# Graph convolution on one core: the second filter layer and the placing matmuls in 32-column parts of TensorE, with the tiled stages next to each other

## What was changed

`m2` is issued as four matmuls of 32 output rows (32 weight columns) each, where it was one of 128, and `place_tiles` likewise: 64 and 16 matmul instructions of a group in place of 16 and 4. `m2` now runs in one piece. The order on TensorE in a step becomes m2(s), m1(s+2), sum_tiles(s-2), place_tiles(s-3), so that all but m1 use the same four-column-part tiling. The tile sums move to the first-layer bank pair of the other parity, which makes them wait for the first activation of group s+1; the placing, the copy ahead of it and the addition to the aggregate each come one step later or more, with four buffers for `place` and `own_sel`, and one more step at the end. On VectorE the two clamps, the selection work and the addition to the aggregate stand ahead of the filter's maximum; on ScalarE the copy comes after the first layer's logarithm.

```diff
-            def m2(g, k, h, halves, tiles=(0, 1)):
+            def m2(g, k, halves):
                 b = k % 2
-                if h == 0:
-                    pe.wait_ge(a1_ready, g + 1)
-                    pe.wait_ge(bias_laid, g + 1)
-                for j in tiles:
-                    for kf in range(KF):
-                        e0 = h * GE + kf * HE + j * P
-                        last = nc.tensor.matmul(u2[b][:, h, j * F:(j + 1) * F], a1[:, b, e0:e0 + P],
-                                                m2_sb[:, kf, :], start=False, stop=(kf == KF - 1),
-                                                skip_group_check=True)
-                if 1 in tiles and (h == 1 or halves):
-                    last.then_inc(m2_done, 1)
+                pe.wait_ge(a1_ready, g + 1)
+                pe.wait_ge(bias_laid, g + 1)
+                for h in range(2):
+                    for j in range(2):
+                        for kf in range(KF):
+                            e0 = h * GE + kf * HE + j * P
+                            for c in range(0, P, TWIN):
+                                last = nc.tensor.matmul(u2[b][c:c + TWIN, h, j * F:(j + 1) * F],
+                                                        a1[:, b, e0 + c:e0 + c + TWIN], m2_sb[:, kf, :], start=False,
+                                                        stop=(kf == KF - 1), skip_group_check=True)
+                    if h == 1 or halves:
+                        last.then_inc(m2_done, 1)
...
             def m1(...)
-                if positive(g - 3):
-                    pe.wait_ge(agg_added, g - 3)
+                added = g - 5 if fits else g - 4
+                if positive(added):
+                    pe.wait_ge(agg_added, added)
+                if fits and positive(g - 4):
+                    pe.wait_ge(tiles_copied, g - 4)
...
             def sum_tiles(...)
+                if tail:
+                    pe.wait_ge(tiles_copied, g - 1)
                 if u1_busy:
-                    pe.wait_ge(a1_ready, g + 3)
+                    pe.wait_ge(a1_ready, g + 4)
                 pe.wait_ge(sel_ready, g + 1)
                 for j in range(TILES):
-                    last = nc.tensor.matmul(tile_sum[b][j * TWIN:(j + 1) * TWIN, :], own_sel[:, b, j, :],
+                    last = nc.tensor.matmul(tile_sum[(k + 1) % 2][j * TWIN:(j + 1) * TWIN, :], own_sel[:, k, j, :],
                                             msg[:, k, j * F:(j + 1) * F], start=True, stop=True, skip_group_check=True)
...
             def place_tiles(...)
                 for h in range(KF):
-                    last = nc.tensor.matmul(win_sum[b][:, h, :], tiles_sb[:, b, h * P:(h + 1) * P], place[:, b, :],
-                                            start=True, stop=True, skip_group_check=True)
+                    for f in range(0, P, TWIN):
+                        last = nc.tensor.matmul(win_sum[b][f:f + TWIN, h, :], tiles_sb[:, b, h * P + f:h * P + f + TWIN],
+                                                place[:, k, :], start=True, stop=True, skip_group_check=True)
...
             def step(s, k, fits, q):                       # TensorE
-                if mid:
-                    m2(s, k, 0, halves)
-                if end and fits:
-                    sum_tiles(s - 2, k2, messages, u1_busy=mid)
-                if mid:
-                    m2(s, k, 1, halves, (0,))
-                if end and fits:
-                    place_tiles(s - 2, k2)
-                if mid:
-                    m2(s, k, 1, halves, (1,))
-                if not edge or s + 2 < NG:
-                    m1(s + 2, (k + 2) % UNROLL, q + (k + 2) // UNROLL)
+                if not edge or s < NG:
+                    m2(s, k, halves=edge and s == NG - 1)
+                if not edge or s + 2 < NG:
+                    m1(s + 2, (k + 2) % UNROLL, q + (k + 2) // UNROLL, fits)
+                if end and fits:
+                    sum_tiles(s - 2, k2, messages, busy, tail)
+                if fits and (not edge or 0 <= s - 3 < NG):
+                    place_tiles(s - 3, (k - 3) % UNROLL, tail)
...
             def step(s, k, fits):                          # ScalarE
                     ln2(s - 1, k - 1)
-                if fits and (not edge or 0 <= s - 2 < NG):
-                    copy_tiles(s - 2, k - 2)
                 if not edge or s + 1 < NG:
                     ln1(s + 1, k + 1)
+                if fits and (not edge or 0 <= s - 3 < NG):
+                    copy_tiles(s - 3, k - 3)
...
             def step(s, k, fits, q):                       # VectorE
-                if mid and fits:
-                    match_own(s - 1, (k - 1) % UNROLL)
                 if mid:
                     clamp2(s - 1, k - 1)
                 if mid and fits:
+                    match_own(s - 1, (k - 1) % UNROLL)
+                if not edge or s + 1 < NG:
+                    clamp1(s + 1, k + 1)
+                if mid and fits:
                     place_own(s - 1, (k - 1) % UNROLL)
                     weigh_own(s - 1, (k - 1) % UNROLL)
-                if not edge or s + 1 < NG:
-                    clamp1(s + 1, k + 1)
+                if add:
+                    add_own(s - 4, win_sum[k % 2], start)
                 if mid:
                     filt(s - 1, k - 1)
-                if end and fits:
-                    add_own(s - 2, win_sum[k % 2], start)
```

More of the change, by code:

```diff
@@ L123, in gnn_resnorm_kernel @@
         tile_off = sb("tile_off", [P, NG])
-        place = sb("place", [P, 2, WIN])
-        own_sel = sb("own_sel", [P, 2, TILES, TWIN])
+        place = sb("place", [P, 4, WIN])
+        own_sel = sb("own_sel", [P, 4, TILES, TWIN])
         tiles_sb = sb("tiles_sb", [P, 2, F])
@@ L403, in copy_tiles @@
                     act.wait_ge(win_done, g - 1)
-                nc.scalar.activation(tiles_sb[:, b, :], tile_sum[b], ACT.Copy).then_inc(tiles_copied, 1)
+                nc.scalar.activation(tiles_sb[:, b, :], tile_sum[(k + 1) % 2], ACT.Copy).then_inc(tiles_copied, 1)
             def step(s, k, fits):
@@ L441, in edges @@
                 if fits:
-                    copy_tiles(NG - 2, NG - 2)
+                    copy_tiles(NG - 3, NG - 3)
                 for half in range(2):
@@ L445, in edges @@
                 if fits:
+                    copy_tiles(NG - 2, NG - 2)
                     copy_tiles(NG - 1, NG - 1)
@@ L513, in h1, with m1 @@
                 last.then_inc(h1_done, 1)
-            def m1(g, k, c):
+            def m1(g, k, c, fits=True):
                 b = k % 2
                 pe.wait_ge(att_loaded[k // 2], c * 16 + 16)
-                if positive(g - 3):
-                    pe.wait_ge(agg_added, g - 3)
+                added = g - 5 if fits else g - 4
[3 more added lines that the diff above has]
+                    pe.wait_ge(tiles_copied, g - 4)
                 for h in range(KF):
@@ L544, in sum_tiles @@
-            def sum_tiles(g, k, messages, u1_busy):
-                b = k % 2
+                pe.wait_ge(a1_ready, g + 1)
[10 more added lines that the diff above has]
+                        last.then_inc(m2_done, 1)
@@ L547, in sum_tiles @@
+            def sum_tiles(g, k, messages, u1_busy, tail):
                 pe.wait_ge(msg_ready, messages)
+                if tail:
+                    pe.wait_ge(tiles_copied, g - 1)
                 if u1_busy:
-                    pe.wait_ge(a1_ready, g + 3)
+                    pe.wait_ge(a1_ready, g + 4)
                 pe.wait_ge(sel_ready, g + 1)
                 for j in range(TILES):
-                    last = nc.tensor.matmul(tile_sum[b][j * TWIN:(j + 1) * TWIN, :], own_sel[:, b, j, :],
+                    last = nc.tensor.matmul(tile_sum[(k + 1) % 2][j * TWIN:(j + 1) * TWIN, :], own_sel[:, k, j, :],
@@ L553, in sum_tiles, with place_tiles @@
                                             msg[:, k, j * F:(j + 1) * F], start=True, stop=True, skip_group_check=True)
                 last.then_inc(msg_read, 1)
-            def place_tiles(g, k):
+            def place_tiles(g, k, tail):
                 b = k % 2
+                if tail:
+                    pe.wait_ge(agg_added, g - 1)
                 pe.wait_ge(tiles_copied, g + 1)
@@ L569, in window @@
                     for j in range(TILES):
-                        last = nc.tensor.matmul(win_sum[k % 2][:, h, :], msg[:, k, j * F + h * P:j * F + (h + 1) * P],
+                        last = nc.tensor.matmul(win_sum[(k + 1) % 2][:, h, :],
+                                                msg[:, k, j * F + h * P:j * F + (h + 1) * P],
                                                 sel[:, k % 2, j, :], start=(j == 0), stop=(j == TILES - 1))
@@ L594, in step @@
                 edge = isinstance(s, int)
-                mid = not edge or s < NG
                 end = not edge or 0 <= s - 2 < NG
-                halves = edge and s == NG - 1
                 messages = s if edge and s - 2 == NG - 1 else s - 1
-                k2 = (k - 2) % UNROLL
```

(60 more changed lines are left out.)

## What the kernel has to compute

```python
h1 = h @ aw_W + aw_b
C = 0.5 * (jnp.cos(edge_weight * (PI / CUTOFF)) + 1.0)
Wf = ssp(ssp(edge_attr @ m1_W + m1_b) @ m2_W + m2_b)      # ssp = softplus - log 2
Wf = Wf * C[:, None]
msg = h1[src] * Wf
agg = jax.ops.segment_sum(msg, dst, num_segments=n_nodes)
out = ssp(agg @ o1_W + o1_b) @ o2_W + o2_b
x = layernorm(x + out)
```

## Where the time went without the edit

| what | value |
|---|---|
| time, median of 3 runs | 727.63 us (727.33 to 730.45) |
| time of the profiled execution | 729.44 us |
| its span | 727.6 us |
| granted TensorE clock, mean share of full speed | 0.983 |
| TensorE matmul busy | 692.1 us (95%) |
| TensorE weight load busy (overlaps) | 487.8 us (67%) |
| VectorE busy | 633.1 us (87%) |
| ScalarE busy | 601.5 us (83%) |
| GpSimd busy | 529.8 us (73%) |

### Profiler output for the unedited kernel

How to read it: one execution, slowest core, us unless ns; L and a number is a source line. 1 busy time by engine, 2 the same in 40 slices (tenths; PEclk the granted TensorE clock), 3 DMA queues, 4 the chain that set the end, 5 groups by cost and what they waited for, 6 DMA issues and landing times.

```text
span 727.6 us, 13587 instructions
## 1 busy us (share of the span) xinstructions
PE 692.1 (95%) x4015; PEld 487.8 (67%) x4016; DVE 633.1 (87%) x1095; ACT 601.5 (83%) x691; POOL 529.8 (73%) x554
## 2 busy tenths in 40 slices
PE   6999999999999999999999999999999999985892
PEld 5776766677777677677776677777677677752572
DVE  5479989999999999999999999999999999982685
ACT  2189989999999999999999999999999999970474
POOL 3088888888888888888888888888888888889000
PEclk9999999999999999999999999999999999996997
DMA  8634384334343434343433434343434333320012
GB/s 282 214 107 118 107 284 134 115 105 118 102 115 104 119 101 119 104 115 103 120 104 112 115 107 116 101 116 105 117 101 120 104 115 105 105 87 10 21 59 97
DMA packets 40758, 83.80 MB, mean 115 GB/s; under 512 B 8228, under 2 KB 19647, under 8 KB 40743
## 3 DMA queue, kind: packets, MB, share of 16 engines
q0 software_dynamic: 19968, 54.55, 26.1%
q1 hardware_dynamic: 20775, 29.07, 13.1%
HBM read 77.11 MB, written 6.48 MB: 115 GB/s over the span
## 4 chain that ended last, share of the span: by engine, by line
POOL 59%; issue 23%; PE 7%; DMA 3%; DVE 3%; POOLq 2%; ACT 1%; SPq 1%; ACTq 0%; DVEq 0%
POOL msg L334 55%; POOL idx_now L321 4%; PE psum L664 3%; DMA msg<-h_table,idx_now 2%; PE psum L676 2%; PE psum L511 2%; DMA xT_sb<-in_xT 1%; POOLq L321 1%; DVE a L940 0%; POOLq L330 0%; DVE stats L955 0%; ACT z L482 0%; DVE e L932 0%; POOLq L342 0%; ACT e L460 0%
## 5 line engine op out<-in xcount | busy, mean ns | idle before, releaser
L334 POOL DMA_INDIRECT msg<-h_table,idx_now x416 | 473.5, 1138 | 112.2 <-issue 95.7
L538 PE MATMUL psum<-m_sb,a 128*128 128x256 f32 x1664 | 436.5, 395 | 2.1 <-ACT psum L389 1.2
L538 PEld LDWEIGHTS psum<-m_sb,a 128*128 128x128 f32 x1664 | 291.3, 190 | 105.9 <-issue 43.7
L396 ACT ACTIVATE e<-e,half_one 128x1024 f32<-128x1024 f32 (+1 forms) x105 | 119.8, 1142 | 51.4 <-DVE e L777 51.4
L786 DVE SCALAR_TENSOR_TENSOR e<-psum,e 128x1024 f32<-128x1024 f32 (+1 forms) x105 | 127.5, 1214 | 26.9 <-ACT e L396 26.1
L794 DVE TENSOR_TENSOR msg<-e,msg 128x1024 f32<-128x1024 f32 (+1 forms) x105 | 127.1, 1210 | 4.5 <-DMA msg<-h_table,idx_now 4.4
L758 DVE SCALAR_TENSOR_TENSOR a<-psum,e 128x1024 f32<-128x1024 f32 x104 | 126.6, 1217 | 1.3 <-ACT e L375 1.2
L375 ACT ACTIVATE e<-e,half_one 128x1024 f32<-128x1024 f32 x104 | 118.3, 1138 | 5.6 <-DVE e L750 5.6
L524 PE MATMUL psum<-att,m_sb 64*128 64x256 f32 x832 | 117.7, 402 | 0.0
L370 ACT ACTIVATE e<-psum 128x1024 f32<-128x1024 f32 x104 | 106.5, 1024 | 12.5 <-PE psum L524 11.2
L389 ACT ACTIVATE psum<-m_bias 128x1024 f32<-128x1024 f32 x104 | 106.9, 1028 | 3.7 <-PE psum L638 3.5
(11 more groups left out here) (71 smaller groups left out, 333.1 us busy)
## 6 DMA issues: line engine op xcount, KB each, us to landing
att<-in_attrT SPq DMA_DIRECT2D x52, 256.0 KB
msg<-h_table,idx_now POOLq DMA_INDIRECT x416
z<-in_x SPq DMA_DIRECT2D x1, 3200.0 KB, 15.2
h_table<-h_sb SPq DMA_DIRECT2D x12, 256.0 KB, 3.2
out<-z SPq DMA_DIRECT2D x5, 512.0 KB
xT_sb<-in_xT SPq DMA_DIRECT2D x1, 1152.0 KB, 9.8
xT_sb<-in_xT SPq DMA_DIRECT2D x2, 512.0 KB, 6.0
xT_sb<-in_xT SPq DMA_DIRECT2D x1, 1024.0 KB, 7.4
```

Source lines behind the costliest of these rows:

```text
L334: pool.indirect_dma_start(msg[:, k, j * F:(j + 1) * F], None, h1_table, bass.IndirectOffsetOnAxis(idx_now[:, k, j:j + 1], 0))\
L396: nc.scalar.activation(part(e2[:, b, :], half), part(e2[:, b, :], half), ACT.Ln, bias=half_one[:, 0:1], scale=0.5).then_inc(ln2_done, 1)
L538: last = nc.tensor.matmul(u2[b][:, h, j * F:(j + 1) * F], a1[:, b, e0:e0 + P], m2_sb[:, kf, :], start=False, stop=(kf == KF - 1), skip_gro ...
```

## Forecast, written ahead of the run

TensorE was taken to bound the kernel before, and VectorE's 5.55 us with some waiting after, at 5.68 us a group. The sum was 727.6 - 26 + 1.5 = 703 us, with a range of 690 to 738 us.

## Measured

The kernel now needs 3.7% less time.

| | before | after |
|---|---|---|
| time, median | 727.48 us (4 runs, 726.84 to 730.45) | 700.56 us (4 runs, 699.03 to 702.32) |
| ratio | | 0.9626, 95% interval 0.9606 to 0.9646 |
| span of the profiled execution | 727.6 us | 699.2 us |
| TensorE matmul / weight load busy | 692.1 / 487.8 us | 637.8 / 399.3 us |
| VectorE / ScalarE / GpSimd busy | 633.1 / 601.5 / 529.8 us | 620.4 / 590.9 / 501.0 us |

The kernel became 26.9 us faster by the medians; the profiled executions differ by 28.4 us, and all of that comes from the middle stage. The messages on VectorE (the products of filter weights and gathered rows) run from 45.9 us (start of the first) to 658.8 us (start of the last) before, and from 48.1 to 632.6 us after: 612.9 against 584.5 us for 103 steps, 28.4 us less.

A forecast was written before the change was run, and what follows sets the result against it.

The forecast's parts named there:

- TensorE sets the pace before: Middle stage, 104 groups at 5.93 us each: TensorE has no idle time and sets the pace, VectorE close behind.
- Four 32-column matmuls cost what one whole-array matmul costs: TensorE's m2 and placing: if four 32-column matmuls cost one whole-array matmul, both stay equal in time.
- the feared limit by the rate of instructions: TensorE's m2: 64 matmuls take 4.56 us against about 3.85, giving about 759 us; slower by over 0.5% had chance 0.22.
- A change of tiling costs some 0.2 us, two fewer save 0.4 us: TensorE's step: each tiling change costs some 0.2 us; four before and two after take away about 0.4 us.
- TensorE would need 5.5 us: Middle stage: TensorE's need per group after the change, if m2 and the placing stay equal.
- VectorE's own work is 5.55 us, from its busy share, and with some waiting sets a pace of 5.68 us: Middle stage: VectorE, busy 93.6 of 100 us, then sets the pace; 0.25 us less in 104 groups, 26 us.
- One more step at the end gives 1 to 2 us back: Kernel's end: the extra step costs 1 to 2 us, entered in the sum as 1.5 us.
- GpSimd might hold its pace of 5.93 us a group (about 727 us): GpSimd's gathers in the chain that ended last: if their pace doesn't shorten, the time stays near 727 us.

## Looking back

### Why the prediction was right, with terms of its sum mis-sized

**Main cause of the outcome.** The kernel went from 727.48 to 700.56 us because TensorE, which had no idle time in the stage of the 104 groups, takes 5.38 us a group where it doesn't wait, in place of 5.93. The kernel kept 0.28 us of these 0.55 us, as messages then waited for gathered rows. The 0.55 us come from two places. Two fewer changes of tiling a step shortened m2 from 3.91 to 3.64 us and the tile sums from 0.57 to 0.46 us, together 0.38 us; and the placing in 32-column parts takes 0.22 in place of 0.39 us, 0.17 us. Crossing order and tiling showed that it is the changes: with the placing alone in parts, between whole-array matmuls (six changes), the kernel took 737.32 us, slower than before; with both in parts in the old order (two changes) it took 706.17 us; with the new order and only the placing put back to whole (four changes) 717.82 us. The new order with nothing in parts took 708.54 us: leaving m2 unbroken saves one change (three in place of four), 0.20 us a group. In the four of these trial kernels in which TensorE stayed without a gap, the time followed its step: 6.04, 5.81, 5.81 and 5.73 us a group gave 737, 717, 718 and 709 us (m2 alone in parts in the old order is the 717).

**Point by point.**

- *TensorE sets the pace before.* Right: edits of nothing but how its matmuls are issued moved the time both ways, to 737.32 us with the placing alone in parts and to 706.17 us with both in parts.
- *Four 32-column matmuls cost what one whole-array matmul costs.* Right for m2, which in one piece takes 3.60 us whole and 3.59 to 3.64 us in 64 parts; the feared limit by the rate of instructions (about 759 us, reckoned with 3.85 us for m2 before, which took 3.91) didn't come, although the program has nearly twice the instructions. Wrong for the placing, which the prediction kept equal: its moving part is only 64 columns, and four whole matmuls followed one another at 0.1 us, with weight loads of 192 ns each before and 111 ns each after, which overlap (16 parts in 0.22 us). This term was put at nothing and measured 0.17 us.
- *A change of tiling costs some 0.2 us, two fewer save 0.4 us.* The sum was right (0.38 us); the unit price isn't one number. One change less by the new order alone was worth 0.20 us, and the next one less (all in parts, the placing's own gain taken off) 0.18 us: 0.38 us. Elsewhere a pair cost 0.30 us around the sums, 0.18 us around a whole-array placing between halves of m2 in parts, 0.28 us around a placing in parts between whole halves of m2, and 0.26 us around a whole-array placing in the new order, of which the change behind the placing made only 0.08 us. So a change costs 0.08 to 0.20 us here, by where it stands. The Trainium skill (TensorEngine Tiling (Array Packing), Key Properties) says that a change of tiling mode, not of the tile alone, drains TensorE. The traces agree: from the sums to the next matmul of m2 it is 0.57 us where the tiling changes and 0.43 us where m2 has the sums' own tiling.
- *TensorE would need 5.5 us.* It takes 5.38 us where it doesn't wait, by the placing's 0.17 us less a little. With one gather of four left out its shortest steps took 5.31 us, so its need is no more than that.
- *VectorE's own work is 5.55 us, from its busy share, and with some waiting sets a pace of 5.68 us.* The pace was nearly right (5.64 us), the reason wrong. VectorE's work is 5.37 us, not 5.55: with one of four gathers left out it was busy without a gap at that pace. The busy share of before counted too much, because an instruction that is followed at once gives up its last 0.08 us to the next (in the kernel after, a 1.21 us message at 404.18 is followed at 405.31), and before a wait it doesn't. What fills the rest is 0.27 us a group lost to late gathered rows.
- *One more step at the end gives 1 to 2 us back.* It didn't: behind the last message's start the kernel after is 2.2 us shorter (66.6 against 68.8 us), and its first message starts 2.2 us later, so the two ends together changed nothing.
- *GpSimd might hold its pace of 5.93 us a group (about 727 us).* It didn't: with both in parts in the old order GpSimd's cycle fell to 5.71 us, and no message waited for a gather from 300 to 500 us. In the kernel after, the gathers do come late: GpSimd's cycle is 5.63 us, and nearly every other message waits about 0.43 us for gathered rows. TensorE's gain of 0.55 us a group was cut to about 0.28 us by this. With one gather of four left out the kernel took 669.76 us, 30.8 us less.

So the time of 703 us was met within 3 us partly by luck, as two errors met: TensorE and VectorE were both quicker than forecast, and the gathers, which the sum didn't reckon with, took that back.

**What stays open.** Why GpSimd takes 5.63 us for four gathers in the kernel after. At 0.95 us each, 0.30 us between them and some 0.4 us for the copy of the indices ahead of them, they would take about 5.1 us, an estimate from its rows, and stay below VectorE's 5.37 us. But some gathers last longer:

```profile
402.61 0.98 POOL L334 DMA_INDIRECT msg<-h_table,idx_now  x1 [0.16 <-POOL idx_now L321]
403.89 0.95 POOL L334 DMA_INDIRECT msg<-h_table,idx_now  x1 [0.30 <-issue]
405.15 1.87 POOL L334 DMA_INDIRECT msg<-h_table,idx_now  x1 [0.30 <-PE psum L558]
```

Beside the long one stand VectorE's two clamps (the minimum of a 128x1024 array and a constant):

```profile
405.31 0.68 DVE L782 TENSOR_SCALAR e<-e 128x1024 f32<-128x1024 f32 x1
...
406.12 0.68 DVE L755 TENSOR_SCALAR e<-e 128x1024 f32<-128x1024 f32 x1
```

The gather of 1.87 us covers both clamps (405.31 to 406.80). This holds in all eight profiled executions: of the 2148 gathers between 200 and 600 us, the 1144 that meet no clamp last at most 1.02 us, and each of the 973 that last over 1.05 us overlaps a clamp. A clamp beside it doesn't always stretch a gather: one from 399.90 to 400.85 us took 0.95 us beside a clamp from 399.93 us, and ended before the second clamp was over. Fewer transfers don't shorten the stretch: with three gathers in place of four the gather beside the two clamps took not 1.87 but 2.47 us. The Trainium skill (SBUF — State Buffer, SBUF: two separate sides) says that a VectorE operation in a two-port mode shuts GpSimd out of the port pair they share, so that it can't write descriptors; its section Who interferes with whom names tensor_scalar, the operation of the clamps, among those that can enter such a mode. The rows would fit that, but they show only that long gathers and clamps go together: no run here took the clamps away, so the cause is argued and not shown.

### What to carry to other kernels

When TensorE has no idle time, read it from start to start, piece by piece: whatever a piece takes beyond its matmuls' own spacing is the price of what stands next to it, and here a change of tiling cost 0.08 to 0.20 us. Four 32-column matmuls cost no more than a whole-array one here, so it pays to put neighbours into one tiling where that leaves fewer changes: the placing alone in parts, between whole ones, added two changes and made this kernel slower by 1.4%, and with the new order all stages but m1 in one tiling made it faster by 3.7%. And when one engine is relieved by 0.55 us, look for the next limits before counting the gain: here the gathers, which no message waited for in the steady stage before, took back half, and VectorE's own 5.37 us stand right behind them.

### What the runs showed of the hardware that wasn't expected

- Placing matmuls with only 64 moving columns are quicker as four 32-column parts (0.22 us for 16) than whole (0.39 us for 4), when their neighbours have the same tiling; the weight loads last 111 and 192 ns.
- The price of a change of tiling isn't fixed: 0.08 to 0.20 us in these kernels, by where it stands.
- Lengths of VectorE's rows overlap by about 0.08 us when instructions follow at once, so 93.6% busy at 5.93 us a group overstated its work of 5.37 us by 0.18 us.
- GpSimd's indirect gathers last 0.95 to 1.02 us when VectorE runs no clamp beside them; every gather above 1.05 us, up to 2.8 us, overlapped one. GpSimd's record showed no gap above 0.3 us with four gathers a group or with three, so its lack of idle time didn't tell whether it was the limit.
